# A state-space scan kernel: ScalarE's Silu, softplus sums on GpSimd, decays three pairs ahead, 16 slots laid out anew

**Trace summary.** The page is one execution under the profiler, slowest core; times in us unless marked ns, Lnnn a source line. Parts: engine busy times, 40 slices in busy tenths (PEclk is TensorE's granted clock), DMA queues, the critical chain, the costliest instruction groups (busy, mean ns, idle before and its releaser), DMA issues.

```text
span 2822.2 us, 38034 instructions
## 1 busy us (share of the span) xinstructions
PE 2314.9 (82%) x13484; PEld 1228.7 (44%) x13484; DVE 2021.1 (72%) x2267; ACT 1333.0 (47%) x2874; POOL 1539.5 (55%) x996
## 2 busy tenths in 40 slices
PE   8888888898677777877877777788787788888888
PEld 5665554555333333333333333333332366555456
DVE  4455447557299998999989999899999644545573
ACT  4445443433354554545454545455554354545334
POOL 3233323113387888878787878877887333334130
PEclk9999999999799998999899999989998799999999
DMA  3000010010000000000000000000000000000000
GB/s 109 0 0 0 0 69 0 0 70 0 10 1 1 1 3 4 12 1 1 1 6 12 1 1 1 6 3 1 1 1 1 0 1 0 0 0 1 1 0 15
DMA packets 9357, 23.54 MB, mean 8 GB/s; under 512 B 1360, under 2 KB 5808, under 8 KB 8208
## 3 DMA queue, kind: packets, MB, share of 16 engines
q1 hardware_dynamic: 9232, 21.87, 2.1%
HBM read 20.82 MB, written 1.05 MB: 8 GB/s over the span
## 4 chain that ended last, share of the span: by engine, by line
DVE 30%; issue 28%; PE 24%; POOL 12%; ACT 6%; POOLq 0%; DVEq 0%; DMA 0%; SPq 0%; ACTq 0%
DVE ps L1161 11%; DVE arena L1166 10%; POOL arena L530 7%; PE ps L610 3%; PE ps L949 3%; PE ps L584 3%; POOL arena L1209 3%; DVE arena L1136 2%; PE ps L901 2%; POOL arena L1234 2%; PE ps L593 2%; PE ps L572 1%; ACT arena L1092 1%; PE ps L601 1%; PE ps L735 1%
## 5 line engine op out<-in xcount | busy, mean ns | idle before, releaser
L1234 POOL TENSOR_TENSOR arena<-arena 128x640 f32<-128x640 f32 x512 | 800.1, 1572 | 262.6 <-DVE arena L1166 262.4
L1166 DVE TENSOR_TENSOR_SCAN arena<-arena,ps 128x640 f32<-128x640 f32 x512 | 761.2, 1487 | 17.7
L949 PE MATMUL ps<-arena,rep 32*128 32x320 f32 x2048 | 450.8, 515 | 285.1 <-DVE arena L1166 168.2
L1092 ACT ACTIVATE arena<-ps 128x638 f32<-128x638 f32 x512 | 357.4, 698 | 456.0 <-PE ps L941 454.3
L240 ACT ACTIVATE arena<-ps 128x512 f32<-128x512 f32 (+3 forms) x488 | 267.9, 561 | 529.6 <-PE ps L593 152.9
L530 POOL TENSOR_TENSOR arena<-arena 128x1024 f32<-128x1024 f32 x128 | 242.2, 1893 | 479.8 <-DVE arena L478 479.8
L1161 DVE TENSOR_TENSOR ps<-ps,arena 128x640 f32<-128x640 f32 x512 | 417.7, 816 | 85.9 <-PE ps L949 85.6
L941 PE MATMUL ps<-arena,rate 32*128 32x320 f32 x2048 | 451.5, 519 | 2.2 <-DVE arena L1136 2.2
L949 PEld LDWEIGHTS ps<-arena,rep 32*128 32x128 f32 x2048 | 172.3, 197 | 554.3 <-DVE arena L1166 329.8
L243 DVE COPY arena<-ps 128x512 f32<-128x512 f32 (+1 forms) x344 | 242.5, 710 | 213.6 <-PE ps L291 85.0
L416 ACT ACTIVATE arena<-ps,arena 128x256 f32<-128x256 f32 x512 | 235.1, 477 | 73.8 <-DVE arena L472 73.8
(11 more groups left out here) (144 smaller groups left out, 3465.0 us busy)
## 6 DMA issues: line engine op xcount, KB each, us to landing
bq<-in_bq SPq DMA_DIRECT2D x5, 1024.0 KB, 5.8
bo<-in_bo SPq DMA_DIRECT2D x3, 1024.0 KB, 7.8
m<-in_mtaps SPq DMA_DIRECT2D x4, 512.0 KB, 4.5
resid<-in_x SPq DMA_DIRECT2D x4, 256.0 KB, 4.1
wk<-in_wk SPq DMA_DIRECT2D x2, 512.0 KB, 4.6
wv<-in_wv SPq DMA_DIRECT2D x2, 512.0 KB, 7.5
wo<-in_wo SPq DMA_DIRECT2D x2, 512.0 KB, 8.5
wf<-in_wf SPq DMA_DIRECT2D x2, 512.0 KB, 9.0
```

The source lines that it names most:

```text
L949: mm = nc.tensor.matmul(ps_u(n, k), rep[rows, q * 8:q * 8 + 8, :].rearrange("p e n -> p (e n)"), B["u"][rows, p, i, :], start=True, stop=True)
L1092: nc.scalar.activation(B["da"][:, n % DEEP, :, 1:SEQ], ps_dt_pair[:, :, 1:SEQ], ACT.Exp).then_inc(s["da"], 1)
L1166: nc.vector.tensor_tensor_scan(whole(B["h"], n % HDEEP), whole(B["da"], n % DEEP), ps_dbu(n), 0.0, ALU.mult, ALU.add).then_inc(s["h"], 1)
L1234: nc.gpsimd.tensor_tensor(B["h"][:, n % HDEEP], B["h"][:, n % HDEEP], B["csb"][:, p:p + 1, :].to_broadcast([P, 2, SEQ]), ALU.mult).then_in ...
```

**Old kernel.**

| What | Value |
|---|---|
| median of 3 runs | 2818.55 us (2817.63 to 2824.23) |
| profiled execution, time | 2823.96 us |
| its span | 2822.2 us |
| mean granted TensorE clock | 0.937 |
| first to last spread of `dt` (Mamba stage) | 756.9 to 2215.3 us |
| TensorE matmul busy, whole span | 2314.9 us, 82% |
| VectorE busy | 2021.1 us, 72% |
| GpSimd busy | 1539.5 us, 55% |
| ScalarE busy | 1333.0 us, 47% |

**Computes.**

```python
def mamba_block(x, ip_w, cw, cb, xp_w, dtp_w, dtp_b, A_log, Dp, op_w):
    xz = jnp.einsum('bsd,ed->bse', x, ip_w)
    xi, z = jnp.split(xz, 2, axis=-1)
    conv = depthwise_causal_conv(xi, cw) + cb          # 4 taps
    xi = jax.nn.silu(conv)
    dt, Bm, Cm = jnp.split(jnp.einsum('bse,fe->bsf', xi, xp_w), [DR_, DR_ + DS_], axis=-1)
    dt = jax.nn.softplus(jnp.einsum('bsr,er->bse', dt, dtp_w) + dtp_b)
    dA = jnp.exp(dt[..., None] * -jnp.exp(A_log))
    dBu = dt[..., None] * Bm[:, :, None, :] * xi[..., None]
    # h = dA * h + dBu along the tokens; y = sum over states of h * C
    y = ys + xi * Dp
    y = y * jax.nn.silu(z)
    return jnp.einsum('bse,de->bsd', y, op_w)
for l in range(4):
    h = h + mamba_block(rmsnorm(h, norm_w[l]), ...)
```

**Modification.** Both Silus become ScalarE's own Silu function, each half read straight from PSUM (the gate's half moves from slots 6 and 7 of the front to slots 13 and 15), and behind each the table set with Exp and Ln is asked for again. The softplus' two sums move from VectorE to GpSimd; ScalarE takes over the subtraction of one. The decays are made three slots ahead instead of one, in a ring of six buffers instead of four. The front's work, the reductions and the back are put into other slots; the second convolution is split over two slots. In five slots (`LATE`) TensorE spreads `u` at the start of the slot and `dt` at its end; in the others the two spreads stay together, now ahead of a wait for the decay. The residual add moves to the start of the slots after the sequence's turn.

```diff
 DEEP, HDEEP = 4, 8
+RATES, RATE_LEAD = 6, 3
 FRONT_LEAD = 2
 SPLIT = STATES - FRONT_LEAD
...
-            for n in ("ex", "ez", "cv", "c", "a", "r"):
+            for n in ("e", "w", "l", "q", "r"):
                 two(n)
             for n in ("xi", "zs", "dt", "u", "y"):
                 two(n, 2)
-            two("da", DEEP)
+            two("da", RATES)
...
-                states(SPLIT, STATES, g, l, parity, None, one, two)
+                back = None if g == 0 else (g - 1, (g - 1) // BATCH, (g - 1) % BATCH)
+                states(SPLIT, STATES, g, l, parity, back, one, two)
                 after, layer_after = (None, None) if one is None else one[:2]
-                states(0, SPLIT, after, layer_after, 1 - parity, (g, l, b), after, two)
+                states(0, SPLIT, after, layer_after, 1 - parity, (g, l, b), two, two)
...
+            def convolve(i, taps):
+
+                for k in taps:
+                    mm = nc.tensor.matmul(ps_front, conv_w[:, k, i * P:(i + 1) * P], B["hn"][:, k:k + SEQ], start=(k == 0), stop=(k == CONV - 1))
+                if k == CONV - 1:
+                    mm.then_inc(s["conv"], 1)
+
             def front(n, g, l, p, slot):
                 if n == 1:
                     pe.wait_ge(s["sq"], g + 1)
-                    pe.wait_ge(s["cev"], g + 1)
+                    if g > 0:
+                        pe.wait_ge(s["z"], g * 2)
                     pe.wait_ge(s["resid"], g + (BATCH - 2))
                     nc.tensor.matmul(ps_front, mean_w[:], B["sq"], start=True, stop=True).then_inc(s["ms"], 1)
...
+                if n == 2:
+                    pe.wait_ge(s["hn"], g + 1)
+                    pe.wait_ge(s["fold"], l + 1)
+                    convolve(0, range(CONV))
+                if n == 4:
+                    pe.wait_ge(s["xi"], g * 2 + 1)
+                    convolve(1, range(2))
+                if n == 5:
+                    convolve(1, range(2, CONV))
+                if n == 7:
                     pe.wait_ge(s["w_x"], l * 16 + 16)
-                    pe.wait_ge(s["z"], g * 2 + 2)
-                    pe.wait_ge(s["xi"], g + 1)
+                    pe.wait_ge(s["xi"], g * 2 + 2)
...
-                if n in (9, 10):
-                    i = n - 9
+                if n in (8, 9):
+                    i = n - 8
...
-                if n in (11, 12):
-                    k = n - 11
+                if n in (10, 11):
+                    k = n - 10
...
+                if n in (12, 14):
+                    i = (n - 12) // 2
+                    if i == 0:
+                        pe.wait_ge(s["w_z"], l * 16 + 16)
+                        pe.wait_ge(s["cev"], g + 2)
+                    else:
+                        pe.wait_ge(s["z"], g * 2 + 1)
+                    nc.tensor.matmul(ps_front, w_z[:, i * P:(i + 1) * P], B["hn"][:, CONV - 1:], start=True, stop=True).then_inc(s["z_full"], 1)
+
+            LATE = (2, 5, 12, 13, 14)
+            REDUCE = {6: 0, 7: 1, 8: 2, 11: 3, 13: 4, 15: 5}
+            REDUCE_BACK = {1: 6, 4: 7}
...
-
-            def burst(n, g, l, p, ahead):
-                k = g * STATES + n
+                for n in range(RATE_LEAD):
+                    if n > 0:
+                        pe.wait_ge(s["da"], n + 1)
+                    spread_dt(n, 0, 0, 0)
+
+            def burst_u(n, g, p):
+
                 if n == 0:
                     pe.wait_ge(s["u"], g + 1)
-                pe.wait_ge(s["h"], k + 3)
-                more = n + 1 < STATES or ahead is not None
-                if more:
-                    pe.wait_ge(s["da"], k + 2)
-                    if n + 1 == STATES:
-                        pe.wait_ge(s["rate"], ahead[1] + 1)
+                pe.wait_ge(s["h"], g * STATES + n + 3)
+                spread_u(n, p)
+
+            def burst_dt(n, g, l, p, after):
+
+                m = n + RATE_LEAD
+                if m < STATES or after is not None:
+                    pe.wait_ge(s["da"], g * STATES + m + 1)
+                    if m == STATES:
+                        pe.wait_ge(s["rate"], after[1] + 1)
                         pe.wait_ge(s["dt"], g + 2)
-                spread_u(n, p)
-                if n + 1 < STATES:
-                    spread_dt(n + 1, g, l, p)
-                elif more:
-                    spread_dt(0, g + 1, ahead[1], 1 - p)
+                    if m < STATES:
+                        spread_dt(m, g, l, p)
+                    else:
+                        spread_dt(m - STATES, after[0], after[1], 1 - p)
...
             def back(n, g, l, p, ahead):
-                if n == 0:
-                    reduce(6, g, l, p)
-                if n == 2:
-                    reduce(7, g, l, p)
-                if n == 12:
+                if n in REDUCE_BACK:
+                    reduce(REDUCE_BACK[n], g, l, p)
+                if n == SPLIT:
                     pe.wait_ge(s["w_o"], l * 16 + 16)
                     pe.wait_ge(s["yg"], g * 2 + 3)
-                    if ahead is not None:
-                        pe.wait_ge(s["cev"], g + 4)
-                    else:
-                        pe.wait_ge(s["cev"], ALL + 1)
+                    pe.wait_ge(s["z"], min(g * 2 + 6, ALL * 2))
+                    if g + 2 >= ALL:
                         pe.wait_ge(s["resid"], g + BATCH)
                     for i in range(2):
                         mm = nc.tensor.matmul(ps_front, w_o[:, i * P:(i + 1) * P], B["y"][:, p, i, :], start=(i == 0), stop=(i == 1))
             def states(lo, hi, g, l, p, before, after, ahead):
                 for n in range(lo, hi):
                     if g is not None:
-                        burst(n, g, l, p, after)
+                        if n not in LATE:
+                            pe.wait_ge(s["da"], g * STATES + min(n + RATE_LEAD + 1, STATES if after is None else n + RATE_LEAD + 1))
+                        burst_u(n, g, p)
+                        if n not in LATE:
+                            burst_dt(n, g, l, p, after)
                     if before is not None:
                         back(n, before[0], before[1], 1 - p, ahead)
-                    if g is not None and n in (4, 6, 8, 10, 12, 14):
-                        reduce((n - 4) // 2, g, l, p)
+                    if g is not None and n in REDUCE:
+                        reduce(REDUCE[n], g, l, p)
                     if ahead is not None:
                         front((n + FRONT_LEAD) % STATES, ahead[0], ahead[1], ahead[3], ahead[2])
+                    if g is not None and n in LATE:
+                        burst_dt(n, g, l, p, after)
...
-                if n in (3, 4):
-                    i = n - 3
+                if n in (3, 6):
+                    i = (n - 3) // 3
                     act.wait_ge(s["conv"], g * 2 + (i + 1))
-                    nc.scalar.activation(B["cv"][:, 0, i, :], ps_front, ACT.Identity, bias=layer_vector(l, V_CONVB + i)).then_inc(s["cv"], 1)
-                if n == 4:
-                    act.wait_ge(s["cv"], g * 2 + 2)
-                    nc.scalar.activation(ex, whole(B["cv"]), ACT.Exp, scale=-1.0).then_inc(s["xe"], 1)
-                if n == 5:
-                    act.wait_ge(s["xc"], g + 1)
-                    nc.scalar.activation(ex, ex, ACT.Ln).then_inc(s["xl"], 1)
-                    act.wait_ge(s["xl"], g + 1)
-                    nc.scalar.activation(ex, ex, ACT.Exp, scale=-1.0).then_inc(s["xs"], 1)
-                if n in (6, 7):
-                    i = n - 6
-                    act.wait_ge(s["z_full"], g * 2 + (i + 1))
-                    act_copy(B["zs"][:, p, i, :], ps_front).then_inc(s["z"], 1)
-                if n == 7:
-                    act.wait_ge(s["z"], g * 2 + 2)
-                    act.wait_ge(s["zs"], g + 1)
-                    nc.scalar.activation(ez, whole(B["zs"], p), ACT.Exp, scale=-1.0).then_inc(s["ze"], 1)
+                    nc.scalar.activation(B["xi"][:, p, i, :], ps_front, ACT.Silu, bias=layer_vector(l, V_CONVB + i)).then_inc(s["xi"], 1)
+                    act.preload_act_table_set("natural_log_exp_and_others")
...
                 if n == 10:
                     act.wait_ge(s["abs"], g * 2 + 2)
-                    nc.scalar.activation(ex, a, ACT.Exp, scale=-1.0).then_inc(s["e"], 1)
+                    nc.scalar.activation(whole(B["e"]), whole(B["l"]), ACT.Exp, scale=-1.0).then_inc(s["e"], 1)
                 if n == 11:
                     act.wait_ge(s["bfull"], g + 1)
                     act_copy(B["bsb"][:, p, :], ps_front).then_inc(s["bev"], 1)
                     act.wait_ge(s["e"], g + 1)
-                    nc.scalar.activation(whole(B["c"]), ex, ACT.Identity, bias=1.0).then_inc(s["w"], 1)
-                    nc.scalar.activation(whole(B["cv"]), ex, ACT.Square, scale=0.5 ** 0.5).then_inc(s["q"], 1)
+                    nc.scalar.activation(whole(B["w"]), whole(B["e"]), ACT.Identity, bias=1.0).then_inc(s["w"], 1)
                     act.wait_ge(s["w"], g + 1)
```

(138 more changed lines are left out.)

8 lines of the change are left out of this document (removed).

**Effect.** New time over old: 1.0436, so slower.

The change made the kernel slower: 2940.37 us (2939.03 to 2941.83) against 2818.09 us, a ratio of 1.0436 with a 95% interval of 1.0419 to 1.0452. The Mamba stage, from the first to the last spread of `dt`, grew from 1458 to 1581 us, that is from 45.6 to 49.4 us a sequence; the rest of the span kept its time to within 6 us (1364 us before, 1358 us after).

A forecast was written before the change was run, and what follows sets the result against it. VectorE was taken to bound the Mamba stage: about 40.5 us a sequence instead of 44.9, 4.4 us less, times 32 sequences is 140 us, so 2680 us; 8 times in 10 between 2615 and 2750 us.

The forecast's parts named there:

- VectorE's term: Mamba stage: two softplus instructions and a wait leave VectorE's path, 4.3 us a sequence less, its work down to 37.8 us.
- the table loads' size and number: ScalarE, Mamba stage: up to eight loads a sequence at 1.28 us add 10.3 us; ScalarE ends near 28 us of 40.
- decays three slots ahead: Mamba stage: decays made three slots ahead should hide ScalarE's table loads, up to 10.3 us a sequence.
- TensorE "comes close to VectorE's new 37.8 us": Mamba stage: TensorE, busy 35.4 us a sequence, gains perhaps 2 to 3 us from five separated spreads.
- VectorE keeps only 2.8 us of waiting: Mamba stage: most of the 2.8 us of other waiting stays, some moved to TensorE or GpSimd's longer softplus chain.
- The rival that came closest in number: ScalarE's in-order list stalls behind every Silu, eight loads land on VectorE's path: 2945 us; chance of slower 0.07.
- GpSimd keeps room: Mamba stage: GpSimd has room left despite its longer softplus chain; no size given.

**Why the prediction was wrong.**

The forecast was 2680 us, 5% faster; measured were 2940 us, 4.3% slower.

**What was right.** VectorE's term. Without the two softplus instructions its work was put at 37.8 us a sequence; measured were 38.4 us (777.3 us busy in 1000 us, 49.4 us a sequence). Also the table loads' size and number: eight a sequence at 1.28 us, ScalarE busy 29.9 us a sequence where 28 us were forecast. And decays three slots ahead do hide most of the loads: TensorE waits 131 us in the stage for exponentials with the loads, 113 us with Silu replaced by Relu and no load. In the trace a load begins 0.02 us after the exponential in front of it, and the Silu 0.02 us after the load, so a change of the table set takes 1.32 us from one activation to the next. The Trainium skill's page "ScalarE: Activation LUTs", section "What ACT_TABLE_LOAD costs", has the same 1283 ns but adds 1380 ns of draining for each switch; this trace does not show that part, and the measurement decides.

**The step that failed: TensorE "comes close to VectorE's new 37.8 us", and VectorE keeps only 2.8 us of waiting.** The forecast took VectorE as the bound, 37.8 us of work and some 2.8 us of waits a sequence. TensorE's work was summed as 35.4 us plus 2 to 3 us for the separated spreads, as if at the old clock and without waits in its own list. It works its list in order, and the new list has stops in it. Measured after the change: TensorE is 42.5 us busy and 6.9 us idle, which is the 49.4 us of a sequence. Of the idle time 4.1 us are waits for exponentials and 2.1 us the wait for one gate multiply. VectorE, with 38.4 us of work, waits the other 11.0 us, 9.3 us of it for spreads of `u` from TensorE.

**The main cause is where the gate stands in the new order of slots, with the spreads separated.** The matmul that starts the second half's sum over the states with the skip term (`xi` times D) has to wait until VectorE's first gate multiply has read that bank. The gate moved from behind the scan of slot 11 to behind that of slot 12, and the skip matmul from slot 12 to slot 13. There it stands right behind a spread of `u`; the spread of `dt` and the output projection, which had filled the time between, come behind it. TensorE stops there for 2.18 us in each sequence, its granted clock falls from 2.4 to 1.2 GHz, and the matmuls behind it take nearly twice as long (a spread of `dt` 1.44 us instead of 0.81) for 10 to 21 us, now on the path that sets the end. With the gate put back behind slot 11 and nothing else, the kernel took 2793.1 us, 1.2% faster than before: that one place cost 147 us, more than the 122 us by which the change is slower. Some 118 us of it is the same matmuls at a higher clock (42.5 to 38.8 us a sequence, 32 sequences; clock 0.84 to 0.94). That it is the clock more than the wait is borne out by a run which only adds work: with a spread of `u` repeated twice in the stop, and the gate where the change has it, ten executions took 2818 to 2881 us, 58 us and more below the change, and the shorter ones had the higher clock (0.95 over the span, the change 0.90). The Trainium skill's page "TensorE: Matmul & The Clock Gate", section "A second HAM failure mode: psum-queue depth-cycling", tells of a kernel whose short pauses between groups of matmuls make the clock go to and fro between its two levels, at a loss of throughput; both runs agree with it: the stop itself was 2.1 us a sequence, 69 us in all, and taking it away gained 147 us.

**The rival that came closest in number did so by luck.** Eight table loads, all on VectorE's path, were to give 2945 us, and 2940 us were measured. But with Silu replaced by Relu and no load left the kernel took 2888 us, still 2.3% slower than before: the loads as the change has them cost 52 us. They are dear where the spreads are not separated: with the gate put back and the spreads together, the kernel took 2875 us with the loads and 2756 us without. So the five separated spreads are not a mere addition to TensorE's work: with the gate put back, joining them made the kernel 82 us slower; with the gate where the change has it, joining them made it 98 us faster (2842.6 us), and the stop in front of the skip matmul was gone, the spread of `dt` standing there. And with the spreads joined, putting the gate back made it 33 us slower, at a lower clock and with the same waits for exponentials. So the gate's place is a fault of this order of work and not of every order.

**What stays open.** Also with the gate put back the kernel is 113 us short of the forecast. Another 37 us of that go when the loads are left out and the spreads joined (2756 us). In that run TensorE still waits 3.2 us a sequence for the last softplus sum, which the change moved to GpSimd and which the forecast gave no price of its own ("GpSimd keeps room"); at one boundary up to 1.35 of 3.19 us are its place behind GpSimd's products with C, but no run moved it. Three more things were not run: the spreads joined in slot 13 alone, which would tell the filling of the stop from the other four slots; the gate put back and the loads left out with the spreads still separated; and what lowers the clock when the gate is put back with the spreads joined.

**What to carry to other kernels.**

When work is taken off the busiest engine, sum the next engine's list again with the waits that stand inside it: an in-order engine with 14% idle time can be the bound. A wait placed directly in front of TensorE's next matmul costs more than its length if the granted clock falls behind it (here 2.1 us of waiting and 4.6 us of time a sequence), so look for such a stop first in the rows in order of time; moving one producer a slot earlier, or putting other matmuls ahead of the wait, can be worth more than the change itself. Try such a move in the order of work that you mean to keep: the same move gained 147 us in one order and lost 33 us in another. And count a table load by what stands behind it in ScalarE's list, not by ScalarE's busy share.

**What was not expected of the hardware.**

Work that is thrown away made a kernel faster: one spread of `u` a sequence done three times, 2940 us down to 2818 to 2881 us. The repeated spread writes the same values once more, and all that it does is to fill a stop of TensorE.

The same VectorE instruction of the softplus, on tiles of the same form, took 0.80 us in the stretch from 1500 to 1800 us of the change, and 2.00 us in that of the kernel with the gate put back (the group rows, first of the change, then of that kernel):

```profile
L1144 DVE SCALAR_TENSOR_TENSOR arena<-arena 128x640 f32<-128x640 f32 x6 | 4.8, 799 | 0.0
```

```profile
L1144 DVE SCALAR_TENSOR_TENSOR arena<-arena 128x640 f32<-128x640 f32 x7 | 14.0, 2004 | 0.0
```

In order of time, VectorE's instruction and GpSimd's product with C beside it (L1240), first after the change, then with the gate put back:

```profile
1634.09 0.80 DVE L1144 SCALAR_TENSOR_TENSOR arena<-arena 128x640 f32<-128x640 f32 x1
1634.25 2.03 POOL L1240 TENSOR_TENSOR arena<-arena 128x640 f32<-128x640 f32 x1 [0.51 <-DVE arena L1176]
```

```profile
1510.62 1.55 POOL L1240 TENSOR_TENSOR arena<-arena 128x640 f32<-128x640 f32 x1 [0.52 <-DVE arena L1176]
1510.84 2.01 DVE L1144 SCALAR_TENSOR_TENSOR arena<-arena 128x640 f32<-128x640 f32 x1
```

In both the one that starts second takes longer: the product 2.03 us instead of 1.55, or VectorE's instruction 2.01 us instead of 0.80. So it is in 31 of the 32 sequences of either run; in the remaining one no GpSimd instruction runs beside it, and it takes 0.83 and 0.82 us. This fits one instruction holding up the other while both run, but no run changed the order of these two alone. With the gate put back it matters: the last softplus sum on GpSimd waits for this instruction, and TensorE then stops 1.40 us for that sum.
